# Moving a quarter's last normalisation steps into the next quarter, and the last tile's closing to VectorE

## The edit

- ScalarE: `squares` of a quarter's tile 7 goes behind the first relu of the next quarter, `normalise` of tile 6 behind its second, `normalise` of tile 7 behind its fourth. The last quarter keeps its order.
- VectorE: at the end of a quarter, `add_routed` of tile 6 goes ahead of the first Sinkhorn iteration and the units of the quarter after next (a unit is three iterations), and `add_routed` of tile 7 ahead of the second unit; in the third quarter `add_routed` of tile 6 goes between the two halves of `split_down`.
- The multiply by gamma and the addition to the row of the kernel's very last tile go from GpSimd to VectorE.

```diff
@@ gpsimd, quarter
                 finish(n + 6, 6)
-                finish(n + 7, 7)
+                if more:
+                    finish(n + 7, 7)
@@ scalar, quarter, in the loop over g and c behind the relu and square
+                        if q and (g, c) == (0, 0):
+                            squares(q - 1, GT + 3)
+                        if q and (g, c) == (0, 1):
+                            normalise(q - 1, GT + 2)
+                        if q and (g, c) == (0, 3):
+                            normalise(q - 1, GT + 3)
@@ scalar, end of quarter
                 squares(q, GT + 2)
-                squares(q, GT + 3)
-                normalise(q, GT + 2)
-                normalise(q, GT + 3)
+                if not more:
+                    squares(q, GT + 3)
+                    normalise(q, GT + 2)
+                    normalise(q, GT + 3)
@@ vector, end of quarter
                 if prepares:
                     first_logits(q + 2)
                     first_sums(q + 2)
-                    iterations(q + 2, 0, 1)
                 if q == NQ - 2:
                     for c in range(IC // 2):
                         split_down(c)
+                add_routed(q, GT + 2)
                 if q == NQ - 2:
                     for c in range(IC // 2, IC):
                         split_down(c)
                 if prepares:
-                    units(q + 2, 0, 2)
-                add_routed(q, GT + 2)
+                    iterations(q + 2, 0, 1)
+                    units(q + 2, 0, 1)
+                add_routed(q, GT + 3)
                 if prepares:
-                    units(q + 2, 2, ADV[q + 1] - 2)
+                    units(q + 2, 1, ADV[q + 1] - 1)
                 if q == NQ - 2:
                     ahead(GT)
-                add_routed(q, GT + 3)
@@ vector, behind the last quarter
+            n, t = QT * NQ - 1, QT - 1
+            dve.wait_ge(nrm_ok, n + 1)
+            v.tensor_tensor(z[:, t % 4, :], z[:, t % 4, :], gammab[:, :], ALU.mult).then_inc(last_scaled, 1)
+            dve.wait_ge(beta_ok, n + 1)
+            dve.wait_ge(last_scaled, 1)
+            dve.wait_ge(out_ok, Z + n)
+            v.tensor_tensor(x1[:, t, :], x1[:, t, :], z[:, t % 4, :], ALU.add).then_inc(out_ok, 1)
```

More of the change, by code:

```diff
@@ L229, in adaln_ffn @@
         sk_ready, sk_act = sem("sk_ready"), sem("sk_act")
+        last_scaled = sem("last_scaled")
         sk = sem("sk")
```

## The computation

```python
def sinkhorn_log(logits, num_iters=50, tau=0.1):      # per row, 4x4
    ...
x = x + _L0_ffn_ref(_L0_cond_ref(x, weights, itok), ...)   # mixing: H_res, H_pre, H_post per row
xc = _L1_cond_ref(x, ...)                                  # x @ w_eff.T
logits = einsum(xc, gate_w); routing_weights, _ = top_k(logits, 2)
h = relu(einsum(xc, up_w)) ** 2
shared_out = einsum(h, down_w)
routed_out = ((xc @ fc1_w) @ expert_w * sum(routing_weights)) @ fc2_w
mu, var = mean(s), var(s)                                  # s = shared_out + routed_out
x = x + (s - mu) * rsqrt(var + 1e-5) * ln_gamma + ln_beta
```

## Baseline

| what | value |
|---|---|
| median of three runs | 762.26 us |
| profiled execution's own time | 765.63 us |
| its span | 763.9 us |
| TensorE matmul (PE) busy | 707.9 us, 93% |
| VectorE (DVE) busy | 629.7 us, 82% |
| ScalarE (ACT) busy | 303.6 us, 40% |
| GpSimd (POOL) busy | 308.1 us, 40% |
| mean granted TensorE clock | 0.958 of full speed |

### One profiled run, no edit

The page is one execution under the profiler, slowest core; times in us unless marked ns, Lnnn a source line. Parts: engine busy times, 40 slices in busy tenths (PEclk is TensorE's granted clock), DMA queues, the critical chain, the costliest instruction groups (busy, mean ns, idle before and its releaser), DMA issues. The chain is left out here.

```text
span 763.9 us, 11306 instructions
## 1 busy us (share of the span) xinstructions
PE 707.9 (93%) x2874; PEld 488.5 (64%) x2874; DVE 629.7 (82%) x3241; ACT 303.6 (40%) x600; POOL 308.1 (40%) x350
## 2 busy tenths in 40 slices
PE   5898997966999999999999999899999987899994
PEld 2783455865755677657656755575577546787783
DVE  6898999998999999979999999989999996501300
ACT  2262234622414572244225833551453136326622
POOL 4004329200008844054077735601794263035725
PEclk9998988976999999999999999999999999999998
DMA  8420008200000031012000101100002002000001
GB/s 227 159 84 28 0 1 275 84 1 1 0 2 15 29 121 60 1 42 70 1 14 29 47 24 42 43 28 0 14 29 70 16 27 70 1 14 15 28 10 46
DMA packets 20186, 33.72 MB, mean 44 GB/s; under 512 B 3976, under 2 KB 5128, under 8 KB 20128
## 3 DMA queue, kind: packets, MB, share of 16 engines
q1 hardware_dynamic: 20128, 33.06, 13.2%
HBM read 24.66 MB, written 8.39 MB: 43 GB/s over the span
## 5 line engine op out<-in xcount | busy, mean ns | idle before, releaser
L522 PE MATMUL sb<-dn,rT 128*128 128x512 f32 x384 | 172.9, 592 | 0.5 <-DVE z L1306 0.5
L1198 DVE SCALAR_TENSOR_TENSOR x<-h,coef,x 128x128 f32<-128x128 f32 x512 | 161.2, 362 | 1.5 <-issue 1.3
L381 POOL TENSOR_TENSOR held<-none 128x1 f32<-128x1 f32 x52 | 16.8, 324 | 305.4 <-ACT junk L907 271.7
L522 PEld LDWEIGHTS sb<-dn,rT 128*128 128x128 f32 x384 | 70.8, 190 | 71.6 <-issue 68.5
L522 PE MATMUL ub<-x1T_hi,w_hi 128*128 128x512 f32 x256 | 76.7, 423 | 8.5 <-ACT sel L930 4.3
L965 ACT ACTIVATE rts<-rb,rw 128x512 f32<-128x512 f32 x32 | 22.0, 687 | 131.4 <-PE rb L522 119.9
L1306 DVE SCALAR_TENSOR_TENSOR z<-sb,rts 128x512 f32<-128x512 f32 x32 | 21.3, 670 | 61.4 <-issue 61.2
L1229 DVE RECIPROCAL uv<-red 128x16 f32<-128x16 f32 (+1 forms) x356 | 71.7, 239 | 0.0
L1224 DVE RECIPROCAL uv<-red 128x16 f32<-128x16 f32 (+1 forms) x356 | 71.6, 239 | 0.0
L522 PE MATMUL ub<-x1T_hi,w_lo 128*128 128x512 f32 x256 | 71.2, 401 | 0.0
L1220 DVE TENSOR_TENSOR kt<-kb,uv 128x64 f32<-128x64 f32 (+1 forms) x356 | 65.8, 222 | 5.2 <-DVE uv L1229 2.7
(11 more groups left out here) (209 smaller groups left out, 1342.7 us busy)
## 6 DMA issues: line engine op xcount, KB each, us to landing
xin<-in_x_dram SPq DMA_DIRECT2D x32, 256.0 KB, 3.8
x<-in_x_dram SPq DMA_DIRECT2D x32, 256.0 KB, 2.7
out_dram<-x SPq DMA_DIRECT2D x32, 256.0 KB, 2.0
dn<-in_L_ffn_up_w_dram SPq DMA_DIRECT2D x1, 2048.0 KB, 10.4
dn<-in_L_ffn_down_w_dram SPq DMA_DIRECT2D x1, 2048.0 KB, 10.6
h<-in_L_cond_weight_dram SPq DMA_DIRECT2D x1, 1024.0 KB, 9.2
z<-in_L_ffn_fc_w_dram SPq DMA_DIRECT2D x2, 512.0 KB, 8.4
rT<-in_L_cond_weights_dram SPq DMA_DIRECT2D x4, 64.0 KB, 5.3
```

The source lines that it names most:

```text
L522: return nc.tensor.matmul(o, lhsT=l, rhs=r, start=start, stop=stop)
L1198: v.scalar_tensor_tensor(xs, src, c, xs, ALU.mult, ALU.add).then_inc(mix, 1)
```

## Measured

The kernel now needs 0.51% more time.

The changed kernel takes 767.05 us (median of five runs, 766.46 to 767.39) against 762.58 us for the kernel before in the same five rounds. The ratio is 1.0051 with a 95% interval of 1.0030 to 1.0072: slower by about half a per cent. In the rounds of the last two experiments one run of the kernel before was in a slower state (1028.48 us, granted clock 0.656); it is left out of every comparison.

What follows compares the result with a forecast made beforehand. It took TensorE to bound the kernel from the first quarter on, waiting for ScalarE alone at the changed places. 6.0 + 1.0 + 1.9 = 8.9 us, less 1.4 us, gave 7.5 us: 754.8 us, between 750.0 and 759.5 us.

Steps and rivals of the forecast that it cites:

- The relu waits: TensorE's waits for the late first relu, 4.3 us at the fourth quarter's start and 2.8 us at two earlier starts.
- 6.0 us back at the fourth quarter: Fourth quarter's start: relu no longer blocked by the second normalisation, 4.3 us of wait plus 1.7 us of slow matmuls saved.
- 1.4 us for waits that move to these low parts: Deduction of 1.4 us for waits only moving to a later relu or VectorE's low parts in the last quarter.
- 1 us net at the starts of the second and third quarter: Earlier quarter starts: 3.8 us on offer, partly given back by VectorE's pulled-forward additions, 1 us net gain.
- The last tile on VectorE: Kernel's end: VectorE multiplies while GpSimd closes tile 6, then adds by itself; 1.9 us back.
- The way to a slower end that the forecast named: First two boundaries: VectorE falls 4 us behind at each, TensorE waits at shared products, about 766 us; chance of slower 0.04.

Runs made afterwards that it cites:

- the last two experiments: The kernel before with the third quarter's reloads of tiles 5 and 6 behind their own stores, 763.58 us; the kernel before unedited, traced again, 765.86 us.

## Review

### Why the forecast was wrong

The forecast was 754.8 us, 7.5 us faster; the kernel took 767.05 us, 4.5 us slower than before.

**Main cause.** In the last quarter VectorE's chain did not move when TensorE's did. That chain mixes tiles 5 to 7 and makes the low parts of the relu blocks, which TensorE needs for its first shared product of that quarter. Right behind its first low part it needs the rows of tile 5; their reload stands in SyncE's in-order queue behind the store of the third quarter's tile 6, and that tile is closed only after its `normalise`, which the change took from behind a late addition of VectorE and put behind the second relu, so that it came no sooner. So the mixing started at 638.8 us (638.4 before) after 7.0 us of new idle time, and TensorE waited 10.2 us for the low parts where it had waited 2.0 us. With nothing but the reloads of tiles 5 and 6 issued right behind their own stores, the changed kernel took 761.71 us in place of 767.05 us; the same edit in the kernel before gave nothing that can be measured (763.58 against 762.94 us, ratio 0.9996 with an interval of 0.9979 to 1.0012).

**The relu waits: right.** Forecast was that TensorE's waits for the first relus, 4.3 and 2.8 us, go away. They went.

**6.0 us back at the fourth quarter: the step that failed.** It took the end of the 4.3 us wait for the relu, and 1.7 us of slow matmuls behind it, as time saved, on the premise that TensorE waits for ScalarE alone there. TensorE did get through its up products sooner: from the quarter's start to the point where it had to wait for the low parts passed 28.7 us (38.94 us to the first shared product, less the wait of 10.22) in place of 35.0 us (36.99 - 1.95), 6.3 us less. All of it and 1.95 us more went into the wait. The forecast asked what the delayed normalisation had been blocking, and not what it releases: the closing of the tile, its store, the reload behind it, the mixing. It kept 1.4 us for waits that move to these low parts; the wait grew by 8.3 us (1.95 to 10.22).

Two things were added on top. GpSimd's closing of tile 7 came to lie on the mixing of tile 5, and 11 mixing steps took 5.06 us, not 2.97. These 2.09 us and the 0.35 us by which the mixing started later are the 2.4 us by which VectorE's chain ended later (first shared product at 662.48 us, before at 660.07 us). The Trainium skill, "SBUF — State Buffer", section "Who interferes with whom", says that a VectorE instruction with two inputs in SBUF contends with a GpSimd instruction that reads SBUF; these steps read two such tensors, and the trace agrees (5.06 against 2.97 us). And after the long wait the first 12 matmuls ran at a granted clock of 0.50 of full speed, the lower of the two levels, 0.63 us each in place of 0.39 us; the stretch from there to the last addition grew by 0.86 us.

**1 us net at the starts of the second and third quarter: wrong in sign.** On offer were 3.8 us (2.8 us of relu waits, 1.0 us of slow matmuls behind them); second and third quarter together became 0.8 us longer (142.74 + 139.45 against 141.28 + 140.07). VectorE's pulled-forward additions cost 3.8 us of idle time at the first quarter's end, as forecast (about 4 us), and 0.7 us at the second's, where 4 us were forecast. But the lateness was passed on further than the forecast followed it: in the second quarter VectorE's first addition came at 387.8 us in place of 384.8 us, with it GpSimd's part of the normalisation, then ScalarE's `normalise` (399.5 us in place of 396.8 us), the Sinkhorn step and the copies of the transposed rows that stand behind it in ScalarE's list (404.5 us in place of 401.8 us), and TensorE waited for these copies, 2.1 us. With the additions put back in the first two quarters alone the kernel took 764.32 us, 2.7 us less than changed. VectorE's wait for the gates, which was to absorb 2.75 us of its lateness, did fall, from 6.7 to 3.0 us in total.

**The last tile on VectorE: right, a little over-sized.** Forecast 1.9 us, measured 1.5 us from the last addition to the end (10.96 to 9.49 us). GpSimd's addition of tile 6, for which VectorE must wait, took 1.52 us beside VectorE's multiply in place of 1.26 us.

**The way to a slower end that the forecast named** (VectorE falls 4 us behind at each of two boundaries, TensorE waits at the shared products, 766 us) gave nearly the time, but mostly by luck. VectorE's lateness was real at the first boundary (3.8 us) and small at the second (0.7 us), TensorE's new waits were 3.6 us for ScalarE's copies and only 1.4 us at a shared product, and putting these additions back gave 2.7 us. With the two reloads moved as well the kernel took 757.36 us, 9.7 us under the changed kernel and 0.67% under the kernel before; the forecast was 1%. So about two thirds of the forecast gain were there, and two chains took them; but that is a kernel with an edit that the change does not have.

**Open.** The kernel before spreads from 761.45 to 766.34 us, and both its traces are of executions near 766 us. They explain 1.8 us of the 4.5 us between the medians: by stretches 2.8 us lost in the last quarter up to the last addition (forecast 4.6 us gained, with the 1.4 us kept for moved waits), 0.8 us lost in the second and third (1 us gained), 1.5 us gained at the end (1.9 us), and 0.4 us gained up to the end of the first quarter. Where the kernel before saves the other 3 us in its faster executions was not seen.

### What to carry to other kernels

When an instruction is moved back because it blocks an engine, follow what it releases as far as what it blocked: here ScalarE's normalisation stood at the head of a chain over GpSimd, a store and an in-order queue of loads to VectorE and back to the engine that had been freed. A load that the next work hangs on should not stand in a queue behind another slot's store; here moving two such loads brought 5.3 us once they were the limit, and nothing before. A wait that vanishes on the busiest engine is a gain only if the next engine's chain moves with it; look for that engine's last wait in the same stretch, and for what it hangs on.

### What the runs showed of the hardware

VectorE's mixing steps nearly doubled beside GpSimd: 0.27 us each (11 in 2.97 us) alone, 0.46 us (11 in 5.06 us) while GpSimd made its passes over a tile. With the normalisation back ahead of the last quarter's relus, four steps took 4.26 us beside GpSimd's passes, and 1.13 us alone. Granted clocks of the stretches while TensorE waited, just after, and later, in the changed kernel (stretch: us, then busy time and instructions of each engine, PEclk, DMA share, GB/s):

```profile
652.30:662.40 10.10, 0.00 (x0) 0.00 (x0) 9.93 (x39) 2.43 (x4) 0.00 (x0) 0.76 0.00 0
662.50:667.50 5.00, 5.00 (x12) 3.94 (x13) 0.00 (x0) 0.00 (x0) 0.00 (x0) 0.50 0.01 3
668.00:672.00 4.00, 4.00 (x19) 3.30 (x18) 0.70 (x2) 0.00 (x0) 0.00 (x0) 1.00 0.00 0
```

The clock fell to the lower level of 1.2 GHz during the wait and stayed there for the first 12 matmuls, so that a wait costs more than its length: their starts lie 0.43 us apart, those of the later ones 0.23 us. A shorter wait does that as well: in the kernel before, the 4.9 us behind the wait of 1.95 us have a granted clock of 0.65, with six matmuls at the full pace first and then eight at the slow one. So only four slow matmuls are new, some 0.8 us of the 0.86 us by which this stretch grew.
